# First attention: eight probability buffers, value products in three batches per pair, sums in another bank, half a key projection ahead

## The diff under test

Eight probability buffers (`pslot`) instead of four, numbered through across the pairs. The value products of a pair are issued in three batches, behind score tiles 4, 8 and 12 (`PV_AT`: 4, 4 and 5 tiles). The sum product of a pair stands directly behind its last batch, in the second half of the bank MI, and VectorE takes the reciprocal from there. The first half of the key projection for the pair after the next stands at the end of a pair, ahead of the next pair's scores. ScalarE takes that half over one head at a time behind tiles 0 and 1, the queries behind tile 3 and the second half of the keys behind tile 4; the eight maximum products are moved to tiles 5 to 11 (`MAX_AT`). For the room of the four new buffers the constants are loaded in ten pieces through two staging slots, and `w_gate` is loaded behind the last pair with a semaphore of its own. VectorE writes the shifts after its additions, and splits the next weights after the fifth maximum.

```diff
--- before.py
+++ after.py
@@ -71,3 +71,4 @@
 LEAD = 5
-MAX_AT = {5: (0,), 6: (1, 2), 7: (3,), 8: (4, 5), 9: (6,), 10: (7,)}
+MAX_AT = {5: (0,), 6: (1,), 7: (2,), 8: (3,), 9: (4,), 10: (5,), 11: (6, 7)}
+PV_AT = {4: (0, 4), 8: (4, 8), 12: (8, 13)}
 
@@ -174,3 +175,4 @@
         wo = sb("w_o", [P, PAIRS, D])
-        craw_const = place("const_r_raw", [P, N_R, P], F32, [top[0] - 4 * (2 * DC * M + 2 * D + 4 * DC * D + PAIRS * D)])
+        craw_const = place("const_r_raw", [P, 2, 4, P], F32, [top[0] - 4 * (2 * DC * M + 2 * D + 4 * DC * D + PAIRS * D)])
+        probx = place("probs_more", [P, 4, 512], F32, [top[0] - 4 * (4 * DC * D + PAIRS * D)])
         cosT, sinT = sb("cos_t", [P, QK]), sb("sin_t", [P, QK])
@@ -297,5 +299,6 @@
 
-        const_copied = sig("const_copied", CHUNKS)
-        weights_in, first_in = sig("weights_in", 4 * 16), sig("first_in", 32)
-        const_in, trig_in, trig_mm, const_t = sig("const_in", 32), sig("trig_in", 4 * 16), sig("trig_mm"), sig("const_trig_ready")
+        const_copied = sig("const_copied")
+        weights_in, wg_in, first_in = sig("weights_in", 3 * 16), sig("w_gate_in", 16), sig("first_in", 32)
+        craw_in, const_in = [sig(f"const_raw_in{j}", 16) for j in range(2)], sig("row_params_in", 16)
+        trig_in, trig_mm, const_t = sig("trig_in", 4 * 16), sig("trig_mm"), sig("const_trig_ready")
         onehot_ready, gbf_ready, pool_chain = sig("onehot_ready"), sig("gbf_ready"), sig("pool_chain", 32)
@@ -378,2 +381,6 @@
 
+        def pslot(n):
+
+            return prob[:, n % 8] if n % 8 < 4 else probx[:, n % 8 - 4]
+
         def vector_adds(p):
@@ -433,2 +440,7 @@
 
+            def load_constants(n):
+
+                k = slice(4 * n, min(4 * n + 4, N_R))
+                sp.dma_start(craw_const[:, n % 2, 0:k.stop - k.start], io["const_r"][:, k]).then_inc(craw_in[n % 2].handle, 16)
+
             sp.dma_start(x0[:], io["x"][0]).then_inc(x0_loaded.handle, 16)
@@ -448,3 +460,4 @@
             load_next(1)
-            sp.dma_start(craw_const[:], io["const_r"]).then_inc(const_in.handle, 16)
+            for n in range(2):
+                load_constants(n)
             sp.dma_start(rows[:], io["rows"].partition_broadcast(P)).then_inc(const_in.handle, 16)
@@ -453,5 +466,9 @@
                 load_next(p)
+                for n in (2 * p - 4, 2 * p - 3):
+                    if 2 <= n < CHUNKS:
+                        sp.wait_ge(const_copied.handle, const_copied.at(n - 2))
+                        load_constants(n)
 
-            sp.wait_ge(const_copied.handle, const_copied.at(0))
-            for dst, name in ((wo, "wo"), (wm, "wm"), (wmT, "wmT"), (wg, "wg")):
+            sp.wait_ge(const_copied.handle, const_copied.at(CHUNKS - 1))
+            for dst, name in ((wo, "wo"), (wm, "wm"), (wmT, "wmT")):
                 sp.dma_start(dst[:], io[name]).then_inc(weights_in.handle, 16)
@@ -462,2 +479,3 @@
             sp.wait_ge(norm.handle, norm.at(PAIRS - 1))
+            sp.dma_start(wg[:], io["wg"]).then_inc(wg_in.handle, 16)
             sp.wait_ge(wo_mm.handle, wo_mm.at(0))
@@ -569,8 +587,8 @@
                         pool.wait_ge(sum_mm.handle, sum_mm.at(i, 0))
-                        pool.tensor_tensor(acc[:, 0], prob[:, 0], prob[:, 1], ALU.add).then_inc(prob_added.handle, 1)
+                        pool.tensor_tensor(acc[:, 0], pslot(KT * p), pslot(KT * p + 1), ALU.add).then_inc(prob_added.handle, 1)
                     else:
                         pool.wait_ge(prob_added.handle, prob_added.at(i, n))
-                        pool.tensor_tensor(acc[:, 0], acc[:, 0], prob[:, kt % 4], ALU.add).then_inc(prob_added.handle, 1)
-                    if kt in (1, 2) and p < PAIRS - 1:
-                        keys(i + 1, 1 - p % 2, kt - 1)
+                        pool.tensor_tensor(acc[:, 0], acc[:, 0], pslot(KT * p + kt), ALU.add).then_inc(prob_added.handle, 1)
+                    if kt in (1, 3) and p < PAIRS - 1:
+                        keys(i + 1, 1 - p % 2, kt // 2)
 
@@ -626,10 +644,15 @@
 
+            def head_keys(i, s, j, h):
+
+                if h == 0:
+                    act.wait_ge(k_mm.handle, k_mm.at(i, j + 1))
+                act.activation(
+                    par[s]["kst"][0:64, h, j * HALF:(j + 1) * HALF].rearrange("p (c n) -> p c n", c=2),
+                    X[j][64 * h:64 * h + 64, :].rearrange("p (c n) -> p c n", c=2)[:, :, 0:QUART],
+                    ACT.Copy).then_inc(k_hi.handle, 1)
+
             def keys(i, s, j):
 
-                act.wait_ge(k_mm.handle, k_mm.at(i, j + 1))
-                for h in range(2):
-                    act.activation(
-                        par[s]["kst"][0:64, h, j * HALF:(j + 1) * HALF].rearrange("p (c n) -> p c n", c=2),
-                        X[j][64 * h:64 * h + 64, :].rearrange("p (c n) -> p c n", c=2)[:, :, 0:QUART],
-                        ACT.Copy).then_inc(k_hi.handle, 1)
+                head_keys(i, s, j, 0)
+                head_keys(i, s, j, 1)
 
@@ -684,4 +707,5 @@
                     act.wait_ge(const_in.handle, const_in.at(0))
+                act.wait_ge(craw_in[n % 2].handle, craw_in[n % 2].at(n // 2))
                 k = slice(4 * n, min(4 * n + 4, N_R))
-                act.activation(cr[:, k], craw_const[:, k], ACT.Copy).then_inc(const_copied.handle, 1)
+                act.activation(cr[:, k], craw_const[:, n % 2, 0:k.stop - k.start], ACT.Copy).then_inc(const_copied.handle, 1)
 
@@ -693,11 +717,12 @@
 
+                    n = KT * p + kt
                     act.wait_ge(st_mm.handle, st_mm.at(i, kt + 1))
-                    if kt < 4:
-                        act.wait_ge(pv_mm.handle, pv_mm.at(i, 0))
-                        act.wait_ge(prob_added.handle, prob_added.at(i, 0))
-                    else:
-                        act.wait_ge(pv_mm.handle, pv_mm.at(i, kt - 3))
-                        act.wait_ge(prob_added.handle, prob_added.at(i, summed(kt - 4)))
-                    act.activation(prob[:, kt % 4], ST[kt % 2][:], ACT.Exp, scale=HD0 ** -0.5).then_inc(p_exp.handle, 1)
+                    if n >= 8:
+                        before, k = divmod(n - 8, KT)
+                        act.wait_ge(pv_mm.handle, pv_mm.at(before, k + 1))
+                        act.wait_ge(prob_added.handle, prob_added.at(before, summed(k)))
+                    act.activation(pslot(n), ST[n % 2][:], ACT.Exp, scale=HD0 ** -0.5).then_inc(p_exp.handle, 1)
 
+                j, side = i + 1, 1 - p % 2
+                first = 0 if p else 1
                 for kt in range(KT):
@@ -705,10 +730,10 @@
                     if p < PAIRS - 1:
-                        if kt == 1:
-                            queries(i + 1, 1 - p % 2)
-                        if kt == 1:
-                            keys(i + 1, 1 - p % 2, 0)
-                        if kt == 2:
-                            keys(i + 1, 1 - p % 2, 1)
+                        if kt in (first, first + 1):
+                            head_keys(j, side, 0, kt - first)
+                        if kt == 3:
+                            queries(j, side)
                         if kt == 4:
-                            dup_queries(i + 1, 1 - p % 2)
+                            keys(j, side, 1)
+                        if kt == 5:
+                            dup_queries(j, side)
                     if kt % 2 and v_tile(p, kt - 1):
@@ -719,3 +744,3 @@
                         copy_constants(2 * p + (kt == 11))
-                    if p < PAIRS - 2 and kt == 9:
+                    if p < PAIRS - 2 and kt == 7:
                         act.wait_ge(w_in.handle, w_in.at(i + 2))
@@ -897,4 +922,2 @@
                 pe.wait_ge(w_split.handle, w_split.at(i))
-                if i == 1:
-                    pe.wait_ge(side_rows.handle, side_rows.at(0))
                 if first:
@@ -910,2 +933,6 @@
 
+                if j == 0:
+                    pe.wait_ge(w_split.handle, w_split.at(i))
+                if i == 1 and j == 0:
+                    pe.wait_ge(side_rows.handle, side_rows.at(0))
                 if first:
@@ -1007,6 +1034,7 @@
 
-                pe.wait_ge(pv_out.handle, pv_out.at(i))
                 pe.wait_ge(prob_added.handle, prob_added.at(i))
+                if i:
+                    pe.wait_ge(recip.handle, recip.at(i - 1))
                 for h in range(2):
-                    m = mm(PV[64 * h:64 * h + 64, NT:2 * NT], ones[:, 0:64], acc[:, 0, h * NT:(h + 1) * NT])
+                    m = mm(MI[64 * h:64 * h + 64, NT:2 * NT], ones[:, 0:64], acc[:, 0, h * NT:(h + 1) * NT])
                 m.then_inc(sum_mm.handle, 1)
@@ -1020,6 +1048,9 @@
 
-                    pe.wait_ge(p_exp.handle, p_exp.at(i, max(0, kt - 1)))
+                    n = KT * p + kt
+                    if n >= 2:
+                        before, k = divmod(n - 2, KT)
+                        pe.wait_ge(p_exp.handle, p_exp.at(before, k + 1))
                     k = slice(kt * P, (kt + 1) * P)
                     for h in range(2):
```

(97 more changed lines are left out.)

## The computation

```python
qn = layernorm(x, ln_q_g, ln_q_b)
q = qn @ Wq * scale
k, v = jnp.split(media @ Wkv, 2, axis=-1)          # media: 1601 x 128
sim = jnp.einsum('bhid,bhjd->bhij', q, k)
sim = jnp.where(media_mask[:, None, None, :], sim, neg_inf)
attn = jax.nn.softmax(sim, axis=-1)
out = jnp.einsum('bhij,bhjd->bhid', attn, v)
x = x + jnp.tanh(attn_gate) * (out @ Wo)
# then a feed-forward block, a gated memory layer (W_mem, W_gate),
# a decoder layer (self and cross attention, MLP) and a second memory layer
```

## Baseline

| what | value |
|---|---|
| time, median of 2 runs | 486.2 us (485.36 to 487.04) |
| the profiled execution's own time | 474.4 us |
| span of the profiled core (core 3) | 472.6 us |
| spans of all cores | 469.1 to 472.6 us |
| TensorE matmul busy in the span | 417.9 us (88%) |
| VectorE, ScalarE, GpSimd busy | 261.4, 218.1, 162.5 us |
| TensorE busy from 60 to 91 us, 91 to 122, 122 to 153 | 30.98, 30.95, 30.98 us, granted clock 1.00 |

### Profiler output for the unedited kernel

The page is one execution under the profiler, slowest core; times in us unless marked ns, Lnnn a source line. Parts: engine busy times, 40 slices in busy tenths (PEclk is TensorE's granted clock), DMA queues, the critical chain, the costliest instruction groups (busy, mean ns, idle before and its releaser), DMA issues.

```text
span 472.6 us, 6981 instructions; the slowest of 8 cores (469.1 to 472.6 us)
## 1 busy us (share of the span) xinstructions
PE 417.9 (88%) x2730; PEld 302.7 (64%) x2730; DVE 261.4 (55%) x404; ACT 218.1 (46%) x403; POOL 162.5 (34%) x154
## 2 busy tenths in 40 slices
PE   1589999999999999998988699898769999979793
PEld 1477676677666676665767598797644444459592
DVE  3767667776777686863321434544649664234213
ACT  2547576666757574734200224607213776711110
POOL 1798839393948475764140003300000000000000
PEclk9879999999999999999989799999988999999769
DMA  7851000100000080005083000000074000000000
GB/s 202 237 200 31 2 17 1 29 0 18 1 18 2 0 238 4 0 4 176 1 229 137 1 0 1 0 1 1 1 252 150 1 1 0 3 1 2 0 1 11
DMA packets 5937, 23.34 MB, mean 49 GB/s; under 512 B 1040, under 2 KB 3088, under 8 KB 4752
## 3 DMA queue, kind: packets, MB, share of 16 engines
q1 hardware_dynamic: 5904, 22.89, 16.4%
HBM read 22.76 MB, written 0.13 MB: 48 GB/s over the span
## 4 chain that ended last, share of the span: by engine, by line
PE 78%; DVE 13%; ACT 3%; DMA 2%; issue 2%; POOL 1%; SPq 1%; ACTq 0%; POOLq 0%; DVEq 0%
PE x L880 24%; PE st L880 23%; PE pv L880 22%; PE mi L880 7%; DMA mask_ints<-in_mask 2%; DVE max_cross L1822 2%; DVE prob_sums L1798 1%; POOL rstd_work L558 1%; DVE bn_stats L1614 1%; DVE max_parts L1698 1%; DVE recip_sum L1718 1%; PE x L1003 1%; ACT cq_blocks L842 1%; DVE k_hi_lo L1472 0%; DVE max_parts L1525 0%
## 5 line engine op out<-in xcount | busy, mean ns | idle before, releaser
L573 POOL TENSOR_TENSOR prob_sums<-prob_sums,probs 128x512 f32<-128x512 f32 x68 | 87.1, 1281 | 19.5 <-ACT probs L701 14.2
L701 ACT ACTIVATE probs<-st 128x512 f32<-128x512 f32 x104 | 60.5, 597 | 55.0 <-PE st L880 50.6
L1525 DVE TENSOR_REDUCE max_parts<-x 128x1 f32<-128x832 f32 x64 | 64.0, 1022 | 27.4 <-PE x L880 27.1
L880 PE MATMUL pv<-probs,v 128*64 128x256 f32 x416 | 64.3, 401 | 1.4 <-DVE recip_sum L1632 1.4
L880 PE MATMUL st<-q_hi_hi,k_hi_lo 128*128 128x256 f32 x208 | 62.7, 326 | 1.3 <-ACT sin_t L678 1.1
L880 PEld LDWEIGHTS st<-q_hi_hi,k_hi_lo 128*128 128x128 f32 x208 | 39.0, 188 | 35.9 <-issue 26.4
L558 POOL TENSOR_TENSOR rstd_work<-rstd_work 128x2 f32<-128x2 f32 x6 | 4.2, 696 | 155.6 <-DVE rstd_work L1469 155.6
L880 PE MATMUL st<-q_lo_shift,k_hi_rows 128*128 128x256 f32 x208 | 53.5, 281 | 0.0
L1822 DVE TENSOR_REDUCE max_cross<-x 128x1 f32<-128x512 f32 x48 | 31.7, 687 | 13.9 <-PE x L880 13.7
L880 PEld LDWEIGHTS st<-q_lo_shift,k_hi_rows 128*128 128x128 f32 x208 | 39.3, 189 | 0.0
L1472 DVE TENSOR_TENSOR k_hi_lo<-x,k_hi_lo 64x832 fp32r<-64x832 f32 x32 | 32.7, 1023 | 7.7 <-ACT k_hi_lo L631 7.4
(11 more groups left out here) (282 smaller groups left out, 868.2 us busy)
## 6 DMA issues: line engine op xcount, KB each, us to landing
w_gate_up<-in_wgu SPq DMA_DIRECT2D x1, 3072.0 KB, 13.1
const_r_raw<-in_const_r SPq DMA_DIRECT2D x1, 2432.0 KB, 12.0
w_ff<-in_w SPq DMA_DIRECT2D x2, 1024.0 KB, 9.1
w_qk<-in_wqk SPq DMA_DIRECT2D x1, 2048.0 KB, 12.9
w_pair<-in_w SPq DMA_DIRECT2D x8, 192.0 KB, 3.2
w_down<-in_wdn SPq DMA_DIRECT2D x1, 1536.0 KB, 18.7
w_o<-in_wo SPq DMA_DIRECT2D x1, 1024.0 KB, 7.7
w_gate<-in_wg SPq DMA_DIRECT2D x1, 1024.0 KB, 12.2
```

Source lines behind the costliest of these rows:

```text
L573: pool.tensor_tensor(acc[:, 0], acc[:, 0], prob[:, kt % 4], ALU.add).then_inc(prob_added.handle, 1)
L701: act.activation(prob[:, kt % 4], ST[kt % 2][:], ACT.Exp, scale=HD0 ** -0.5).then_inc(p_exp.handle, 1)
L880: return pe.matmul(out, lhsT, rhs, start=start, stop=stop, skip_group_check=True)
L1525: dve.tensor_reduce(mxs[:, qt, h, half:half + 1], X[n % 2][:].rearrange("p (c n) -> p c n", c=2)[:, :, 0:QUART], AX.XY, ALU.max).then_inc( ...
```

## Expected

TensorE was taken as the bound. Removing weight switches saves 21 us and the reciprocal 1 to 2 us; new waiting takes back 6 to 8 us, leaving a gain of 14 us: 472 us, between 465 and 481.

## Measured

Change in run time: +0.73%.

The changed kernel isn't faster: its time over that of the kernel before is 1.0073, with a 95% interval of 1.0052 to 1.0094. At 474.2 us before, that is 3.5 us more. Some executions, of the kernel before too, have cores at a granted clock near 0.90, which take about 3% longer, so ratios leave these executions out, and the kernels that had such cores in every execution are compared by the spans of the undisturbed cores, those above 0.93. The forecast counted from 486.2 us, the median of the first two executions; the median of all eleven is 474.2.

The account below looks back on a forecast made before the run.

Parts of the forecast that it names:

- What bounds the kernel where the change acts: From 91 to 122 us TensorE bounds, busy 30.95 of 31.00 us at full clock; the others about 60 to 70%.
- The price of going between 128-column and 64-column weights: On TensorE in each pair: about 0.29 us per round trip, 9 fewer, saving 2.6 us per pair, 21 us over eight.
- the price of the new waits: In each pair: some 0.5 to 1 us of new waiting, 6 to 8 us in all, taken off the saving.
- the late hand-over of the keys: ScalarE's and VectorE's late keys and maxima stall TensorE by 3 us or more per pair, ending at about 489 us.
- the additions at the end: At a pair's end: two last VectorE additions follow the maxima, GpSimd's 1.28 us additions end about as late.
- the path over VectorE: In each pair: ScalarE's second half of keys about 9 us in, eight maxima, two last additions; 22 to 23 us.
- the reciprocal's 1.4 us: In the last pair: the 1.77 us reciprocal its first value product waits for comes off, saving 1 to 2 us.

## Looking back

### Why the prediction was wrong

The forecast was 472 us, between 465 and 481, a gain of 14 us from the 486.2 us of the first two executions. The kernel before takes 474.2 us in the median of all eleven, and the changed kernel 0.7% more. That its 475.5 to 478.7 us lie between 465 and 481 is owed to that starting point and not to the reasoning: 14 us less than 474.2 would have been 460.

- **What bounds the kernel where the change acts: right for the kernel before, and no longer after.** TensorE was busy for 30.95 of 31.00 us from 91 to 122 us. It is idle for 1.5 to 4.5 us of each such stretch now, and the chain that ended last went from 78% to 58% on TensorE.
- **The price of going between 128-column and 64-column weights, 0.29 us for a round trip, was of the right size but somewhat high.** It came from the steps of the last pair, 1.25 us for eight matmuls worth 0.96 us. In the order of before, value products in three batches made TensorE's busy time in five pairs 7.9 us less for 40 round trips, 0.20 us each; in the new order it is 12.1 us less (126.4 to 114.3 us at full clock), 0.30 each. These numbers also hold what waits do to busy time, since a matmul behind a wait is recorded longer (0.39 us in place of 0.28). In the changed kernel the work in seven pairs fell by 13.4 us, where 18 were forecast (2.6 each). The Trainium skill, on the page TensorEngine Tiling (Array Packing), under Key Properties, says that changing the tiling mode drains TensorE; the trace agrees in that a change costs time, 0.20 to 0.30 us for two of them.
- **The step that failed is the price of the new waits: 0.5 to 1 us per pair, 6 to 8 us in all.** TensorE's idle time in the seven pairs behind the first rose from 1.5 us to 15.2 us on the profiled core, 2 us per pair: 6.6 us for maxima that VectorE had not read, 4.0 us for the second half of the keys, 2.2 us for the last additions ahead of the sum, 2.1 us at score tiles and 1.0 us for the shifts of the last pair (counted from 60 to 235 us). The forecast compared each engine's busy time with the shorter pair (17.9 us of VectorE in 22.4) and took the rest for slack. It had named the late hand-over of the keys and the additions at the end as risks, and had put the path over VectorE at 22 to 23 us, which just fitted. Measured from the start of a pair to VectorE's last addition, that path takes 24.9 us in the changed kernel on a core at full clock, where the pair takes 25.0, and 24.0 us with the split moved, where the pair takes 24.0.
- **The forecast had no term for the clock.** In pairs 1, 3 and 5 TensorE waits 1.7 us for its last maximum product and is busy for 0.53 us of 2.2. Behind 9 of 24 such waits in the profiled execution the clock was then 0.5 for 3.4 us, so that a batch that takes 2.3 us at full clock took 4.0; the two cores with three falls each were the slowest, 3.7 us longer in their pairs than the cores without. Fourteen useless matmuls in that wait keep the clock at 1.00 on all cores and bring 3.3 us (ratio 1.0003 in place of 1.0073). On the page TensorE: Matmul & The Clock Gate, under A second HAM failure mode: psum-queue depth-cycling, the Trainium skill says of another kernel that short idle times between groups of matmuls, where they are frequent enough, make the clock swing between its two levels; the trace agrees in that a wait of 1.7 us was enough, in 9 of 24 cases.
- **The cause of that wait was in the diff and was missed.** The fifth maximum product stands behind a batch of value products, so VectorE is idle for 2.2 to 2.5 us; then it has the fifth maximum, the split of the next weights (1.06 to 1.50 us there, 0.55 us elsewhere) and the sixth maximum ahead of it while TensorE waits. The split moved ahead of the fifth maximum, one number in the code, made the kernel 1.0% faster than before (471.5 beside 475.9 us), and two products moved ahead of the batch did the same (0.9907). So 8.1 of the missing microseconds are that one meeting of two moves, 3.3 of them by the clock, and it turns the sign of the outcome.
- **The rest of the missing gain is not a slip of placement.** The three batches alone, in the order of before, shortened the undisturbed cores' spans by 6 us (464.4 beside 470.2 us) and not by 18.6, as much as the changed kernel with its split moved (466.4 beside 472.2 us): pairs of 24.5 and 25.5 us became pairs of 24.3 and 25.0 us. Two thirds of the saving came off TensorE's busy time, and 1.3 us per pair came back as waits on the way from projected keys over ScalarE's copies, VectorE's remainders, eight maxima of 1.02 us and the shifts. Spreading the maxima in that kernel only moved the wait to the row maxima (6.0 us in six pairs) and cost 1.9 us. That this path is the new bound is read from the waits and from the equal lengths above; no kernel with a shorter path was run.
- **The new order costs nothing by itself with batches, and much without.** With a value product behind each tile as before, it makes the kernel 3.6% slower, 16.9 us: TensorE then waits in each pair up to 0.8 us at the sum, 0.2 us at score tiles and 0.9 us at the second maximum product.
- **The last pair:** the reciprocal's 1.4 us did go, as forecast, and the pair shrank by only 0.4 us. TensorE's busy time in it fell by 1.5 us, but it waits 2.5 us in place of 1.4: 0.7 us for the additions to the sum of the pair before, 1.0 us for the shifts, and 0.2 us at each of four score tiles. Behind the pair the last sum waits 0.84 us for its additions, and since it no longer stands among the output products, these start later: 8.6 us from the last copy to the residual in place of 7.9.

The main cause of the measured outcome, in one sentence: in the seven pairs TensorE's work fell by 13.4 us, but it waits 13.7 us longer for VectorE and ScalarE, and on the slowest cores the half clock behind the longest wait adds 4.2 us, with one meeting, the weight split behind a late fifth maximum, making 8.1 us of the loss.

What stays open: how the waits other than that of the split divide between the sum behind the last batch and the later keys, which was read from the trace and not tried in separate kernels; and what decides on which core the clock falls.

### What to carry to other kernels

An engine that is busy all the time hides how near the next path is: before pricing a saving on it, follow one period of the other engines' hand-overs in program order, with the saving in place, and take the longest such path as a bound beside the largest busy sum; a path estimated at 22 to 23 us that "just fits" a pair of 22.4 is a warning and no slack. A block moved as one piece (a batch of products) makes a hole for its consumers in front of it and a rush behind it; put their unrelated work, here the split of the weights, into the hole and never into the rush. A wait on TensorE is priced with the clock that it may cost afterwards, and since the slowest core sets the time, a fall that comes on some cores only still counts.

### What the runs showed of the hardware

- An idle time of 1.7 us on TensorE, in a stretch of 2.2 us with 0.53 us busy, was followed by 3.4 us at half clock in 9 of 24 cases in one execution, three times each on two cores and never on three others with the same wait. Waits of 0.6 us in the pairs between were never followed by it, and waits of 0.7 and 1.0 us with little work between them were, with the split moved, on two of eight cores. Filling the wait of 1.7 us with matmuls whose result nobody reads kept the full clock on all cores.
- The same split of 128 x 384 values took VectorE 0.55 us in the kernel before and with the split moved ahead of the fifth maximum, and 1.06 to 1.50 us among the late maxima of the changed kernel. In the kernel before, no addition of GpSimd ran beside it. With the split moved it began in pair 1 at 76.72 us, where one row of GpSimd's additions ended (76.73) and the next had not begun (76.87); in the changed kernel it began in the middle of a row of additions (79.75 us in a row from 76.67 to 82.35). So GpSimd may be the reason, but no run tried it.
- Going from 128-column to 64-column weights and back costs TensorE 0.20 to 0.30 us by what batches took off its busy time, and 0.29 us by the steps of the last pair. Sixteen value matmuls in a row take 1.88 us, 0.47 us for four.
